# Layer 0's attention: one key and one query projection, with stacks of 96 rows filled by DMA, and half the raw weight buffer

### What does this kernel compute?

```python
# layer 0 attention: 16 heads of 8, window of 32 to either side
q = rope(x @ Wq.T + bq) / sqrt(8);  k = rope(x @ Wk.T + bk);  v = x @ Wv.T + bv
probs = softmax(where(|i - j| <= 32, q @ k.T, -inf));  out = (probs @ v) @ Wo.T + bo
# layer 0 experts: top 2 of 8 by x @ router_W, softmax over the two
y_e = gelu(layernorm(x) @ W1[e] + b1[e]) @ W2[e] + b2[e] + x
# layer 1 attention: 8 heads over 2 key heads of latent width 32, causal, folded weights
# layer 1 experts: top 1 of 8, relu
```

### What was edited?

Layer 0 makes one key and one query projection a pair (kind "P", as layer 1 does), with the bias added on ScalarE and VectorE, stores hi and lo parts to DRAM, and fills key stacks of 96 rows and one query stack for each of the 16 heads, which is zero outside that head's 8 of each 32 rows. The negated maxima go by DMA into two further rows of the query stack, and replace the selector products. The raw buffer holds one expert, its two halves loaded and released singly. The hidden activations `a` have one buffer instead of two. SyncE stores the empty rows earlier, and loads expert rows at planned steps.

```diff
-LATE_EXPERTS = (range(4, E), range(2, E))
-EXPERT_STEPS = ({2 + 3 * i: e for i, e in enumerate(LATE_EXPERTS[0])}, {1 + 2 * i: e for i, e in enumerate(LATE_EXPERTS[1])})
+EXPERT_STEPS = ({1 + 3 * i: e for i, e in enumerate(range(3, E))}, {1 + 2 * i: e for i, e in enumerate(range(2, E))})
+HG = H0 // G0
+STACK_LOADS = (len(STACK) * (1 + HG), 2 * len(STACK))
...
     if n == 0:
-        first = [(x.rstrip("0123456789"), int(x[-1])) for x in PROJECTIONS] + scored
-        first.insert(-2, MT(0))
-        head, first = first[:HEAD], first[HEAD:]
+        first = [("VT", 0), ("V", 0)] + scored
+        head = made
+        if it:
+            first.remove(("A", (0, 0)))
+            head = [("A", (0, 0))]
...
+    first += [MT(1)] if it == PAIRS - 1 else made[:1] + [MT(1)] + made[1:]
...
-        raw2 = sb("raw", [P, 2, 2 * FF])
+        raw2 = sb("raw", [P, 2, FF])
-        a, tx, ys, xrow = cut(tr, (2, FF), (2, P), (YSLOT, P), (NSLOT, ROW))
+        a, tx, ys, xrow = cut(tr, (1, FF), (2, P), (YSLOT, P), (NSLOT, ROW))
-        kst, qst = sb("kst", [P, G0, PTOK], F32R), sb("qst", [P, H1, PTOK], F32R)
+        kst, qst = sb("kst", [P, G0, PTOK], F32R), sb("qst", [P, H0, PTOK], F32R)
...
 # SyncE: experts' weights, stacks, maxima
-                    if E * n + e >= 2:
-                        sp.wait_ge(s.w_lo, E * n + e - 1)
+                    at_least(sp, s.w_lo, 2 * (E * n + e) - 1)
+                    sp.dma_start(raw2[:, 0, :], w1[e]).then_inc(s.w_raw[0], 16)
+                    at_least(sp, s.w_lo, 2 * (E * n + e))
+                    sp.dma_start(raw2[:, 1, :].rearrange("p (c m) -> p c m", c=FC),
+                                 w2[e].rearrange("(c p) m -> p c m", p=P)).then_inc(s.w_raw[1], 16)
...
+                for v, (pk, pq) in enumerate(STACK):
+                    r = DL1 * v
+                    fill(kst[r:r + DL1, 0:(G0, KV1)[n], half], kd[n][it][pk, :, half].rearrange("(h d) t -> d h t", d=DL1))
+                    if n == 1:
+                        fill(qst[r:r + DL1, 0:H1, half], qd[n][it][pq, :, half].rearrange("(h d) t -> d h t", d=DL1))
+                    else:
+                        for j in range(HG):
+                            fill(qst[r + D0 * j:r + D0 * (j + 1), j:H0:HG, half],
+                                 qd[n][it][pq, :, half].rearrange("(g j d) t -> j d g t", g=G0, j=HG)[j])
...
+            empty_slots(0)
+            load_experts(0, 1, 3)
...
 # ScalarE: head of stage 0
-            round_experts(0, 0, 2)
+            round_experts(0, 0, 1)
...
-            round_experts(0, 2, 4)
+            round_experts(0, 1, 2)
...
-                        act.wait_ge(l.at_done, buffer_count(n, it, t))
-                        act.activation(a[:, t % 2, :], HB[:], func).then_inc(l.gelu_done, 1)
+                        act.wait_ge(l.at_done, tile_count(n, it, t))
+                        act.activation(a[:, 0, :], HB[:], func).then_inc(l.gelu_done, 1)
...
 # PE, pass A (max_scores)
-                                    r = slice(HR * (b2 + x2), HR * (b2 + x2 + 1))
-                                    x_ = acc_(S[:, b2 + x2, t * KW:(t + 1) * KW], qst[r, u // 2, q0 + t * P:q0 + (t + 1) * P],
-                                              kst[r, u // 2, q0 + W0 * t:q0 + W0 * t + KW], stop=True)
+                                    x_ = acc_(S[:, b2 + t, x2 * KW:(x2 + 1) * KW], qst[0:KROWS, 2 * u + x2, q0 + t * P:q0 + (t + 1) * P],
+                                              kst[0:KROWS, u // 2, q0 + W0 * t:q0 + W0 * t + KW], stop=True)
...
 # PE, pass B (scores)
-                                acc_(o[:, 0:2 * KW], identb, cb[:, CB["band"]:CB["band"] + 2 * KW], start=True)
-                                acc_(o[:, 0:2 * KW], selc[:, h:h + 1].broadcast_to([P, P]), mt[:, b, :])
-                            for t in range(2):
-                                for x2 in range(2):
-                                    r = slice(HR * (b2 + x2), HR * (b2 + x2 + 1))
-                                    x_ = acc_(S[:, b2 + x2, t * KW:(t + 1) * KW], kst[r, u // 2, q0 + t * P:q0 + (t + 1) * P],
-                                              qst[r, u // 2, q0 + W0 * t:q0 + W0 * t + KW], stop=True)
+                                acc_(o, identb, band, start=True)
+                                x_ = acc_(o, kst[0:KROWS + 2, u // 2, q0 + t * P:q0 + (t + 1) * P],
+                                          qst[0:KROWS + 2, 2 * u:2 * u + 2, q0 + W0 * t:q0 + W0 * t + KW], stop=True)
```

More of the change, by code:

```diff
@@ L41 @@
 NSLOT, YSLOT = 8, 4
-PROJECTIONS = "K0 K1 K2 K3 VT0 Q0 Q1 V0 Q2 Q3".split()
-MADE = 3
-HEAD = 4
-LATE_EXPERTS = (range(4, E), range(2, E))
-EXPERT_STEPS = ({2 + 3 * i: e for i, e in enumerate(LATE_EXPERTS[0])}, {1 + 2 * i: e for i, e in enumerate(LATE_EXPERTS[1])})
+MADE = (2, 3)
+EXPERT_STEPS = ({1 + 3 * i: e for i, e in enumerate(range(3, E))}, {1 + 2 * i: e for i, e in enumerate(range(2, E))})
 EARLY_BY = 4
@@ L101, in constants @@
     c[:, CF["ident"]:CF["ident"] + P] = np.eye(P)
[L102 to L107, removed]
     c[:, CF["desc"]:CF["desc"] + E] = np.arange(E, 0, -1)
@@ L173, in schedule @@
     scored = [("A", (b, u)) for b in range(2) for u in range(nu)]
+    scored.insert(scored.index(("A", (1, 1))), MT(0))
+    made = [("P", k) for k in range(MADE[n])]
     if n == 0:
-        first = [(x.rstrip("0123456789"), int(x[-1])) for x in PROJECTIONS] + scored
-        first.insert(-2, MT(0))
-        head, first = first[:HEAD], first[HEAD:]
-        second = [[B(0, 0), B(0, 1)], [MT(1), B(0, 2), B(0, 3)], [B(0, 4), B(0, 5)], [B(0, 6), B(0, 7)], [C(0, 0)],
+        first = [("VT", 0), ("V", 0)] + scored
[3 more added lines that the diff above has]
+            head = [("A", (0, 0))]
+        second = [[B(0, 0), B(0, 1)], [B(0, 2), B(0, 3)], [B(0, 4), B(0, 5)], [B(0, 6), B(0, 7)], [C(0, 0)],
                   [B(1, 0), B(1, 1)], [OUT(0), B(1, 2), B(1, 3)], [B(1, 4), B(1, 5)], [B(1, 6), B(1, 7)], [C(1, 0)]]
     else:
-        made = [("P", k) for k in range(MADE)]
         first = [("V", 0)] + scored
-        first.insert(first.index(("A", (1, 1))), MT(0))
-        head, first = (made, first) if it == 0 else (first[:MADE], first[MADE:])
-        first += [MT(1)] if it == PAIRS - 1 else made[:1] + [MT(1)] + made[1:]
+        head, first = (made, first) if it == 0 else (first[:3], first[3:])
         second = [[B(0, 0), B(0, 1)], [B(0, 2), B(0, 3)], [C(0, 0)],
                   [B(1, 0), B(1, 1)], [C(0, 1), B(1, 2)], [B(1, 3)], [OUT(0), C(1, 0)], [], [C(1, 1)]]
+    first += [MT(1)] if it == PAIRS - 1 else made[:1] + [MT(1)] + made[1:]
     half_steps = 2 * (tiles + 2)
@@ L244, in build @@
         zeros = f32(trr[:, 0:P])
-        kst, qst = sb("kst", [P, G0, PTOK], F32R), sb("qst", [P, H1, PTOK], F32R)
[L247 to L251, removed]
+        kst, qst = sb("kst", [P, G0, PTOK], F32R), sb("qst", [P, H0, PTOK], F32R)
+        aw = sb("aw", [P, 4 * PTOK], F32R)
+        wq0h, wq0l, wk0h, wk0l, wv0h, wv0l = (aw[:, x * P:(x + 1) * P] for x in range(6))
         wq1h, wq1l, wkv1h, wkv1l = (aw[:, x * P:y * P] for x, y in ((0, 2), (2, 4), (4, 5), (5, 6)))
-        ones2 = sb("ones2", [P, PTOK], F32R)
         wo0 = sb("wo0", [P, P])
@@ L307, in build @@
         ytok = [nc.dram_tensor(f"ytok{n}", [2 * TOK + P * TILES[0], P], F32).ap() for n in range(2)]
-        kd = [nc.dram_tensor(f"kd{i}", [2, KV1 * DL1, PTOK], F32).ap() for i in range(PAIRS)]
-        qd = [nc.dram_tensor(f"qd{i}", [2, H1 * DL1, PTOK], F32).ap() for i in range(PAIRS)]
+        kd, qd = ([[nc.dram_tensor(f"{x}d{n}{i}", [2, rows[n], PTOK], F32).ap() for i in range(PAIRS)] for n in range(2)]
+                  for x, rows in (("k", (P, KV1 * DL1)), ("q", (P, H1 * DL1))))
         ident = cf[:, CF["ident"]:CF["ident"] + P]
@@ L365, in build @@
         L = [layer_sems(0), layer_sems(1)]
-        s.made_ps, s.made_hi, s.made_lo, s.v_ps, s.v_sb, s.max_sb = (
-            sem(x) for x in ("made_ps", "made_hi", "made_lo", "v_turned", "v_sb", "max_sb"))
-        s.made_out = [sem(f"made_stored{k}") for k in range(MADE)]
+        s.made_ps, s.made_hi, s.made_lo, s.vt_ps, s.vt_sb, s.v_ps, s.v_sb, s.max_sb = (
+            sem(x) for x in ("made_ps", "made_hi", "made_lo", "vt_ps", "vt_sb", "v_turned", "v_sb", "max_sb"))
+        s.made_out = [sem(f"made_stored{k}") for k in range(MADE[1])]
         s.stacked, s.max_in = [sem(f"stacked{b}") for b in range(2)], [sem(f"max_in{b}") for b in range(2)]
-        SU = {k: i for i, k in enumerate(PROJECTIONS)}
+        MADE_BASE, V_BASE, MAX_BASE = (0, MADE[0] * PAIRS), (0, PAIRS), (0, 2 * PAIRS)
+        STORED = ((0, 0), (16 * PAIRS, 16 * PAIRS, 0))
+        STACKED, MAX_IN = (0, 16 * STACK_LOADS[0] * PAIRS), (0, 16 * 2 * PAIRS)
         MUSES = [{k: i for i, k in enumerate(x.split())} for x in
@@ L495, in load_rows, with store_made @@
                 sp.dma_start(xrow[:, k, :], xbuf[n][bass.ds(P * (STEP_TILES[n] * (it - 1) + t), P), :]).then_inc(L[n].row_loaded[k], 16)
[L497 to L503, removed]
```

(190 more changed lines are left out.)

177 lines of the change are left out of this document (50 added, 127 removed).

### What does the profiler show before the change?

The page is one execution under the profiler, slowest core; times in us unless marked ns, Lnnn a source line. Parts: engine busy times, 40 slices in busy tenths (PEclk is TensorE's granted clock), DMA queues, the critical chain, the costliest instruction groups (busy, mean ns, idle before and its releaser), DMA issues.

```text
span 627.2 us, 12690 instructions
## 1 busy us (share of the span) xinstructions
PE 522.4 (83%) x4455; PEld 387.2 (62%) x4456; DVE 383.1 (61%) x902; ACT 258.3 (41%) x452; POOL 135.7 (22%) x146
## 2 busy tenths in 40 slices
PE   3745889999999989999989999466778997997992
PEld 2633346776677766666776667455446776776771
DVE  6975870166752357662347774877746857866754
ACT  2552102364357645358726434350250460460440
POOL 3332773001111101211110223304600111111110
PEclk9877555999999989999989999885577999998997
DMA  8299792000100000110010214028653153153004
GB/s 236 60 192 86 173 92 61 2 1 21 33 22 18 23 19 14 31 29 16 18 27 23 71 37 117 2 88 214 184 163 83 32 169 81 31 168 75 12 18 140
DMA packets 64318, 45.20 MB, mean 72 GB/s; under 512 B 13550, under 2 KB 57721, under 8 KB 64265
## 3 DMA queue, kind: packets, MB, share of 16 engines
q1 hardware_dynamic: 60744, 37.20, 26.8%
q0 software_dynamic: 3520, 7.27, 4.3%
HBM read 26.70 MB, written 17.68 MB: 71 GB/s over the span
## 4 chain that ended last, share of the span: by engine, by line
PE 59%; DVE 15%; ACT 8%; DMA 6%; issue 5%; SPq 5%; POOL 1%; ACTq 0%; DVEq 0%; POOLq 0%
PE S L822 20%; PE M L822 9%; PE XY L822 8%; PE HB L1107 3%; PE AT L1117 3%; DVE vm L1584 2%; PE HB L1109 2%; PE HB L1108 2%; PE HB L1110 2%; DVE cn L1584 2%; SPq L456 2%; ACT tr L745 2%; DMA raw<-in_L_ffn_w 2%; SPq L486 2%; PE XY L1100 1%
## 5 line engine op out<-in xcount | busy, mean ns | idle before, releaser
L630 POOL DMA_INDIRECT ytok<-tr x62 | 59.4, 957 | 375.9 <-DVE tr L1607 371.4
L822 PE MATMUL S<-cb 128*128 128x320 bf16 (+2 forms) x448 | 107.3, 305 | 24.5 <-DVE qst L1520 8.2
L822 PE MATMUL XY<-wt,trr 128*128 x496 | 69.6, 283 | 6.8 <-DVE trr L1594 5.5
L1598 DVE TENSOR_TENSOR trr<-AT,trr 128x512 fp32r<-128x512 f32 x62 | 42.7, 689 | 53.1 <-ACT trr L762 52.4
L822 PEld LDWEIGHTS S<-cb 128*128 128x128 bf16 x448 | 39.9, 105 | 53.5 <-issue 11.1
L822 PEld LDWEIGHTS XY<-wt,trr 128*128 128x128 f32 x496 | 61.3, 190 | 14.6 <-issue 14.5
L772 ACT ACTIVATE pt<-S 128x640 f32<-128x640 f32 x64 | 44.4, 704 | 58.3 <-PE S L822 57.9
L822 PE MATMUL S<-kst,qst 32*128 32x160 f32 (+2 forms) x384 | 60.7, 343 | 0.0
L822 PEld LDWEIGHTS S<-kst,qst 32*128 32x128 f32 (+1 forms) x384 | 43.6, 221 | 20.9 <-issue 20.9
L745 ACT ACTIVATE tr<-XY,gbt 128x128 f32<-128x128 f32 x39 | 17.9, 458 | 92.5 <-PE XY L1100 92.5
L1554 DVE TENSOR_REDUCE mx<-S 128x4 f32<-128x640 f32 x64 | 52.4, 820 | 3.6 <-PE S L822 3.6
(11 more groups left out here) (266 smaller groups left out, 1022.5 us busy)
## 6 DMA issues: line engine op xcount, KB each, us to landing
qst<-qd SPq DMA_DIRECT2D x24, 256.0 KB, 3.7
raw<-in_L_ffn_W SPq DMA_DIRECT2D x16, 256.0 KB, 3.9
raw<-in_L_ffn_w SPq DMA_DIRECT2D x16, 256.0 KB, 4.6
tr<-xbuf SPq DMA_DIRECT2D x62, 65.0 KB, 1.9
wt<-ytok SPq DMA_DIRECT2D x12, 256.0 KB, 4.6
xbuf<-trr SPq DMA_DIRECT2D x1, 2496.0 KB, 18.8
qd<-aw SPq DMA_DIRECT2D x4, 512.0 KB, 4.1
qd<-kst SPq DMA_DIRECT2D x4, 512.0 KB, 3.9
```

The source lines that it names most:

```text
L630: pool.indirect_dma_start(ytok[n], bass.IndirectOffsetOnAxis(ap=xrow[:, k, P:P + 1].bitcast(I32), axis=0), ys[:, t % YSLOT, :], None).then ...
L822: return mm_(o, w, x, start=start, stop=stop, skip_group_check=True)
L1598: V.tensor_tensor(al[:, t % 2, :], AT[:], f32(ah[:, t % 2, :]), ALU.subtract).then_inc(l.lo_done, 1)
```

### What were the times without the change?

| what | value |
|---|---|
| time, median of 3 | 628.24 us (626.71 to 629.34) |
| profiled execution: its own time / span | 629.03 / 627.2 us |
| PE busy | 522.4 us, 83% of the span |
| VectorE / ScalarE / GpSimd busy | 383.1 / 258.3 / 135.7 us |
| mean granted PE clock | 0.885 of full speed |
| chain that ended last | PE 59%, VectorE 15%, ScalarE 8%, DMA 6%, issue 5%, SyncE's queue 5% |
| layer 0, stage 0 / 1 / 2 / 3 | to 139 / 139 to 236 / 236 to 334 / 334 to 395 us |
| layer 1 | 395 us to the end |

### What did the forecast say?

It took PE to bound layer 0's tile stages, 90.6 us busy of 97 at clock 0.98. Savings of 23 and 5 us against losses of 12 and 9 gave 628 - 28 + 21 = 621; predicted 620 us, range 603 to 637.

### Did it help?

The changed kernel takes 655.2 us (median of 4, 654.39 to 656.89) against 628.39 us for the kernel before; it is slower by about 27 us, where 620 us was predicted.

The account below looks back on a forecast made before the run.

Parts of the forecast that it names:

- the sum: Whole kernel: 628 us before, less 28 saved, plus 21 given back, makes 621 us.
- strongest way to slower: Experts take 9 us each, fills delay row loads, single activation buffer ties gelu to transposes, tile stages give 4 us: 638 us.
- PE's saving in the middle stages: Layer 0's middle two tile stages: shorter score units and fewer projection products save about 10 us each, 8 reaching the end.
- A score unit of the second pass: Layer 0's second pass: two masks and two 320-column products take 0.6 us instead of 1.06; sixteen units save about 6 us.
- The charge of 2 us for the first pass: Layer 0's tile stages: the first pass loses its row concurrency, four products in 0.38 us, charged at 2 us.
- Layer 0's last stage: The last tile stage of layer 0 saves 7 us.
- Half the raw buffer: Expert weights load one behind another, 7 us per expert: about 12 us lost in layer 0's first pass, 9 in layer 1.
- Stage 0 of layer 0: Second pass saves 5 us; five experts in the first pass cost about 12 us more.
- moving the empty rows hides the fills: SyncE's queue, blocked two times 10 us by empty rows, now stores them first, so most store waits and fills hide.

### Why was the prediction wrong?

The main cause of the measured outcome is the single activation buffer. With the second buffer restored (its room made by moving two other tiles), the changed kernel falls from 655.2 to 628.98 us; with the single buffer's wait alone put into it, the kernel before rises from 630 to 678.56 us.

- **The step that failed: the sum gave the single buffer nothing.** The prediction named it only in its strongest way to slower, where each tile stage gave 4 us in place of 8, and had 638 us for that way with all its losses. It measured 13.5 and 13.2 us in layer 0's two middle stages (104.7 and 104.2 us with one buffer, 91.2 and 91.0 with two) and 6.6 us over layer 1 from its first tile on (153.3 against 146.6 us), where the relu needs no table loads but still waits. The order of work was there to be read. PE does the scores of a step, then the transposes of the last tile; ScalarE does the gelu of this tile, then the exponentials of those scores. Once the gelu may not start before those transposes, a table load of 1.28 us, the gelu at 0.60, another load at 1.28 and an exponential at 0.71 stand in a row between PE's transposes and its next score unit, and PE was idle for 3.10 us at one such place. Putting the exponentials ahead of the gelu, with one buffer, took the kernel from 655.2 to 645.54 us: 10 us of 26. That the late gelu itself holds most of the rest is likely but not shown, as no run splits it further.
- **The clock was not in the sum.** From the kernel before to the changed one, the mean granted clock of the middle stages went from 0.98 to 0.91, with pauses of 1.8 and 3.1 us on PE in the rows read. Of what the second buffer gives back in them, 6.7 of 13.5 us and 5.7 of 13.2 are PE's busy time for the same work (83.9 to 77.2 us in stage 1), the rest is idle time.
- **PE's saving in the middle stages was about right.** Predicted were about 10 us of PE time a stage, 8 of them at the end. Against the kernel before, the changed kernel with two buffers has 14.5 and 13.2 us less of PE's busy time in them, and they are 6.9 and 6.6 us shorter: PE's idle time in stage 1 rose from 6.4 to 14.0 us and took the other half. A score unit of the second pass takes 0.60 us, as estimated.
- **The charge of 2 us for the first pass was not due.** It was for score products that no longer run side by side; a unit of the first pass took 0.74 us before and 0.69 after.
- **Layer 0's last stage gave 1 to 2 us in place of 7.** With two buffers, from its first tile to the last reciprocal of its attention is 56.7 us against 58.1. That stage has only nine tiles and the same attention, and in its tail (chain of waits) exponentials, contexts and reciprocals follow each other; that these limit it is read from the chain and was not tried.
- **Half the raw buffer was priced too high.** Predicted were 12 us in layer 0 and 9 in layer 1, at 7 us per expert. The loads in layer 1's chain are 4.7 to 6.2 us apart, and from the last reciprocal of layer 0's attention to the first of layer 1's is 77.9 us before and after: on balance nothing was lost there. The loads on the chain did grow, from two of 10.6 us together to five of 16.2, while a store of 6.58 us left it; no run has the half buffer alone. With one half in flight at a time a load lands after 2.9 us in place of 4.4. The 12 us of layer 0 were not measured by themselves either.
- **Stage 0 of layer 0 came out by luck.** A net loss of 7 us was predicted, and 7.1 us came. With two buffers it was 12.9 us, of which 9.1 go away when layer 1's empty rows are stored ten steps later: the key projection's store had waited behind them for 11.2 us, and the query projection behind it. The prediction said that moving the empty rows hides the fills, and overlooked that the second set of them was put just ahead of that store. What the remaining 3.8 us are was not tried; the halved raw buffer and the fills are both in them.

So the sum of 621 had gains and losses of the wrong size and left out the loss that decided. With the second activation buffer and the later empty rows together the kernel takes 619.73 us. That this is next to the predicted 620 us does not confirm the sum: its last stage was some 5 us too large, the 9 us it charged layer 1 for the raw buffer did not show, and these errors cancelled in part.

### What carries over to other kernels?

A second buffer is an order of work: before it is given up, write down for each engine what now stands between its release and its next use, table loads included, and follow that round through all engines once. Work that is saved on the busiest engine is worth little if the saving opens pauses, because the clock may then take back as much again: here, with a buffer given up for the saving, the second buffer's return took 7 us of pauses and 6 or 7 us of busy time at a lower clock out of each middle stage. A store that others wait for should be issued ahead of bulk transfers in the same queue (3.09 us in place of 11.21 here), and a shared staging tile turns that queue's delay into a wait of the whole chain.

### What did the runs show of the hardware?

- A wait ahead of an activation held its table load too: of ScalarE's waits for the transposes, 21.4 us are booked ahead of table loads and 37.5 ahead of the gelu itself. The load took 1.28 us everywhere. The Trainium skill's page "ScalarE: Activation LUTs", section "What ACT_TABLE_LOAD costs", has 1283 ns for the load, and the trace agrees; it adds about 1380 ns of drain for a switch, of which these rows show nothing: the load at 201.03 us begins 0.01 us after the gelu ends, and the exponential 0.02 us after the load ends.
- PE had been idle for 1.83 us before 193.42. The first products behind that pause, up to 194.03, still ran at granted clock 1.00, and from 195.09 the products of a tile came 0.42 us apart (changed kernel, PE). Their granted clock was 0.50, which is 1.2 GHz; in the tile before, from 187.10, at granted clock 1.00 (2.4 GHz), they are 0.24 apart:
```profile
187.10 0.40 PE L1075 MATMUL HB<-wt,trr 128*128 x1
187.34 0.39 PE L1076 MATMUL HB<-wt,trr 128*128 x1
...
195.09 0.63 PE L1074 MATMUL HB<-wt,trr 128*128 x1
...
195.51 0.63 PE L1075 MATMUL HB<-wt,trr 128*128 x1
...
195.94 0.63 PE L1076 MATMUL HB<-wt,trr 128*128 x1
```
The old kernel with the single buffer's wait spent 13 to 15 us a stage more on the same instructions in this way.
- Running the first pass's products side by side on groups of 32 rows, as the kernel before did, brought nothing. Before, with 32 rows:
```profile
161.58 0.43 PE L822 MATMUL S<-cb 128*128 128x320 bf16 x2
161.94 0.45 PE L822 MATMUL S<-kst,qst 32*128 32x160 f32 x4
...
161.94 0.30 PEld L822 LDWEIGHTS S<-kst,qst 32*128 32x128 f32 x4 [0.26 <-issue]
...
162.32 0.50 PE L1107 MATMUL HB<-wt,trr 128*128 x1
```
After, with 96 rows:
```profile
156.95 0.43 PE L820 MATMUL S<-cb 128*128 128x320 bf16 x2
157.12 0.68 PE L820 MATMUL S<-kst,qst 96*128 96x160 f32 x4
157.64 0.60 PE L1084 MATMUL AT<-cf,tr 128*128 128x128 f32 x4
```
The four products take 0.38 us on row groups and 0.52 us on 96 rows, but the masks ahead of them take 0.36 and 0.17 us: what running side by side gains is lost ahead of the first product on row groups, where the weight load (PEld) comes only after 0.26 idle us. Why it comes late is not shown. The Trainium skill's page "TensorE: Matmul & The Clock Gate", section "Why this matters for your kernels", says that a product on 32 rows takes as long as one on all rows and that the gain lies in running several at once; these rows show such a gain, 0.14 us for four products of which two at a time have row groups of their own, and the larger cost beside it.
